# A message-passing kernel of four layers: new orders of the calls on each engine, with the first four and last six iterations written out

## What was changed

All five engines get a new order of calls for the iteration. Iterations 0 to 3 and 31 to 36 are no longer made by that list: each engine has a function `opening` and a function `closing` that name the calls for the groups there in an order of their own (`a0`, `a1`, ... are the first groups, `z0` is the last, `z1` the one before it). The loop keeps 27 iterations. In order of the engines SyncE, TensorE, ScalarE, VectorE and GpSimd the loop's part is this (VectorE's from its second unit on):

```diff
+OPENING, CLOSING = 4, 6
...
-            for i in range(ITERS):
+            for i in range(OPENING, ITERS - CLOSING):
                 iteration(Group(i))
...
             def iteration(i):
-                spill_queries(g2, 0)
-                stack_keys(g2, 0)
+                turn0(g0, 0)
                 stack_queries(g2, 0)
+                turn0(g0, 1)
                 spill_keys(g2, 1)
-                turn0(g0, 0)
-                turn0(g0, 1)
+                spill_queries(g2, 1)
+                load(i.ahead(1), 0)
+                stack_keys(g2, 1)
+                stack_queries(g2, 1)
                 turn1(g1, 0)
                 turn1(g1, 1)
-                spill_queries(g2, 1)
-                stack_keys(g2, 1)
-                stack_queries(g2, 1)
-                load(i.ahead(1), 0)
                 turn2(g3, 0)
-                store(g5, 0)
                 spill_keys(g1, 0)
                 turn2(g3, 1)
+                store(g5, 0)
+                spill_queries(g1, 0)
+                stack_keys(g1, 0)
+            opening()
             iterations(iteration)
+            closing()
...
             def iteration(i):
                 layer2(g4, 1)
                 layer0(g1, 7)
                 weigh_values(g3, 1)
+                scores(g3, 7)
                 layer2(g4, 2)
-                scores(g3, 7)
                 turn_probs(g3, 4)
                 layer2(g4, 3)
+                turn_probs(g3, 5)
                 queries(g2, 1)
                 layer2(g4, 4)
-                turn_probs(g3, 5)
-                values(g2, 0)
+                scores(g2, 0)
                 turn_probs(g3, 6)
-                scores(g2, 0)
                 layer0(g0, 0)
                 turn_probs(g3, 7)
+                scores(g2, 1)
                 weigh_values(g3, 2)
-                scores(g2, 1)
                 weigh_values(g3, 3)
-                values(g2, 1)
+                values(g2, 0)
                 layer0(g0, 1)
                 project_out(g3, 0)
+                scores(g2, 2)
                 layer2(g4, 5)
-                scores(g2, 2)
                 layer0(g0, 2)
                 project_out(g3, 1)
                 layer2(g4, 6)
-                turn_probs(g2, 0)
+                values(g2, 1)
                 layer0(g0, 3)
                 layer2(g4, 7)
                 scores(g2, 3)
+                turn_probs(g2, 0)
+                layer0(g0, 4)
+                scores(g2, 4)
                 keys(g1, 0)
-                layer0(g0, 4)
+                layer0(g0, 5)
+                keys(g1, 1)
                 turn_probs(g2, 1)
-                scores(g2, 4)
+                scores(g2, 5)
+                layer3(g4, 0)
                 queries(g1, 0)
-                keys(g1, 1)
-                layer3(g4, 0)
-                scores(g2, 5)
-                layer0(g0, 5)
+                layer3(g4, 1)
+                layer0(g0, 6)
                 turn_probs(g2, 2)
-                layer3(g4, 1)
                 scores(g2, 6)
-                layer0(g0, 6)
                 layer2(g3, 0)
                 weigh_values(g2, 0)
                 turn_probs(g2, 3)
+            opening()
             iterations(iteration)
+            closing()
...
             def iteration(i):
+                attention_out(g4, 1)
                 norm1(g2, 0)
-                layer0(g1, 0)
-                softmax2(g5, 0)
-                attention_out(g4, 1)
+                layer0(g1, 1)
                 exps(g3, 0)
-                layer0(g1, 1)
+                layer2(g5, 5)
                 exps(g3, 1)
-                layer2(g5, 5)
+                values(g3, 0)
+                layer2(g5, 6)
                 exps(g3, 2)
-                layer2(g5, 6)
-                values(g3, 0)
-                probs_out(g3, 0)
                 layer0(g1, 3)
                 layer2(g5, 7)
                 norm2(g4, 0)
+                layer0(g1, 4)
+                exps(g3, 3)
                 keys(g2, 0)
-                layer0(g1, 4)
-                exps(g3, 3)
+                probs_out(g3, 0)
                 norm3(g5, 0)
+                exps(g3, 4)
                 queries(g2, 0)
-                exps(g3, 4)
+                norm0(g0, 0)
+                probs_out(g3, 2)
+                layer2(g4, 0)
+                exps(g3, 5)
                 keys(g2, 1)
-                probs_out(g3, 2)
-                norm0(g0, 0)
-                layer2(g4, 0)
-                exps(g3, 5)
                 layer2(g4, 1)
                 exps(g3, 6)
                 layer2(g4, 2)
+                probs_out(g3, 4)
                 attention_out(g3, 0)
-                probs_out(g3, 4)
                 layer2(g4, 3)
                 exps(g3, 7)
                 layer2(g4, 4)
+                probs_out(g3, 6)
                 queries(g2, 1)
-                probs_out(g3, 6)
+                layer0(g0, 0)
+                softmax2(g4, 0)
+            opening()
             iterations(iteration)
+            closing()
...
             def iteration(i):
...
+                values(g3, 1)
+                maxima(g3, 4)
+                norm0(g0, 0)
                 keys(g2, 0)
-                values(g3, 1)
-                maxima(g3, 4)
                 invert_sums(g3, 2)
-                norm0(g0, 0)
-                invert_sums(g3, 3)
                 probs_out(g3, 1)
                 layer3(g5, 0)
                 maxima(g3, 5)
+                layer0(g1, 5)
+                invert_sums(g3, 3)
+                invert_sums(g3, 4)
                 queries(g2, 0)
-                layer0(g1, 5)
                 layer3(g5, 1)
-                invert_sums(g3, 4)
+                layer0(g1, 6)
                 maxima(g3, 6)
-                layer0(g1, 6)
                 probs_out(g3, 3)
-                keys(g2, 1)
                 invert_sums(g3, 5)
                 layer0(g1, 7)
+                keys(g2, 1)
+                maxima(g3, 7)
                 invert_sums(g3, 6)
-                maxima(g3, 7)
+                norm1(g1, 0)
+                probs_out(g3, 5)
                 attention_out(g3, 0)
-                norm1(g1, 0)
                 invert_sums(g3, 7)
-                probs_out(g3, 5)
+                maxima(g2, 0)
                 layer2(g4, 0)
-                maxima(g2, 0)
                 probs_out(g3, 7)
                 queries(g2, 1)
                 layer0(g0, 0)
                 maxima(g2, 1)
                 attention_out(g3, 1)
                 weights2(g4, 0)
-                invert_sums(g2, 0)
                 layer0(g0, 1)
                 residual1(g3, 0)
+                invert_sums(g2, 0)
                 maxima(g2, 2)
                 layer0(g0, 2)
+            opening()
             iterations(iteration)
+            closing()
...
             def iteration(i):
                 norm0(g0, 0)
+                normalise_probs(g3, 2)
+                invert_norm(g1, 0)
                 normalise_probs(g3, 3)
-                invert_norm(g1, 0)
-                normalise_probs(g3, 4)
                 split0(g0, 0)
                 split0(g0, 1)
+                normalise_probs(g3, 4)
                 normalise_probs(g3, 5)
                 true_s(g4, 0)
                 normalise_probs(g3, 6)
-                norm1(g1, 0)
                 normalise_probs(g3, 7)
                 negate_max2(g4, 0)
+                norm1(g1, 0)
+                residual3(g5, 0)
                 split1(g1, 0)
                 split1(g1, 1)
-                residual3(g5, 0)
                 normalise_probs(g2, 0)
                 bias(g2, 0)
+                norm2(g3, 0)
                 squares(g0, 0)
-                norm2(g3, 0)
                 normalise_probs(g2, 1)
                 split2(g3, 0)
                 norm3(g4, 0)
                 split2(g3, 1)
-                normalise_probs(g2, 2)
+            opening()
             iterations(iteration)
+            closing()
```

```diff
-                if g.first():
-                    prepare_weights(step)
-                    keep_busy(PV, (5, 5, 2, 2, 3, 1, 3, 40)[step])
-                elif g.n == 1:
-                    keep_busy(PV, (4, 4, 1, 2, 2, 0, 3, 0)[step])
...
-                if g.n == NG - 1:
-                    if step == 0:
-                        pe.wait_ge(R0.drained.sem, R0.drained.at(g, 8))
-                    keep_busy(R0, (2, 2, 2, 3, 24, 2, 0, 20)[step])
...
-                if g.first():
-                    act.wait_ge(const_dve, CONST_SCALES)
-                    high_parts(LATER_SPLITS, const_act)
...
+            @for_group
+            def weights(g, step):
+                if not g.first():
+                    return
+                if step < len(LATER_SPLITS):
+                    _, value, name = LATER_SPLITS[step]
+                    if step == 0:
                         act.wait_ge(weights_loaded, ALL_WEIGHTS)
                         act.wait_ge(first_act, len(FIRST_SPLITS))
                     else:
```

(367 more changed lines are left out.)

663 lines of the change are left out of this document (620 added, 43 removed).

## The program it belongs to

```python
# x: (128, 128, 256) = batches, nodes, features;  adj: (128, 128), symmetric, with ones on the diagonal
def layer0(h, adj, Wq, Wk, Wv):
    rel = adj.T[None] * einsum('bnd,bmd->bnm', h @ Wq.T, h @ Wk.T)
    return einsum('bnm,bmd->bnd', rel / norm(rel, axis=2, keepdims=True), h @ Wv.T)
def layer1(h, adj, ...):             # attention of 8 heads of 32 features, masked by adj
    q, k, v = (split_heads(h @ W + b) for W, b in ...)
    attn = softmax(q @ k.T / sqrt(32) + (1 - adj) * -1e9)
    return (attn @ v) @ Wo + bo
def layer2(h, W, a, beta, adj):      # graph attention by two scores of each node
    h = h @ W
    e = leaky_relu((h @ a1)[:, :, None] + (h @ a2)[:, None, :], 0.2) * adj
    return elu(softmax(e, axis=2) @ h + beta * h)
def layer3(h, adj, b):
    A = adj @ h; C = adj @ h + b[None, :, None]
    return max(relu(A[:, :, None, :] + (C - A)[:, :, :, None]), axis=-1)
for layer in (layer0, layer1, layer2, layer3):
    x = x + layer(maximum(layernorm(x), 0), adj, ...)
```

## Baseline

| | before |
|---|---|
| median of 3 runs | 1312.18 us |
| the profiled execution | 1311.73 us |
| its span in the trace | 1309.9 us |
| TensorE busy | 1195.8 us (91%) |
| ScalarE (ACT) busy | 1109.4 us (85%) |
| VectorE (DVE) busy | 1105.0 us (84%) |
| GpSimd (POOL) busy | 979.7 us (75%) |
| first and last x_bias (one for each of the 32 groups) | 85.3 and 1221.4 us |

### Its profile

The page is one execution under the profiler, slowest core; times in us unless marked ns, Lnnn a source line. Parts: engine busy times, 40 slices in busy tenths (PEclk is TensorE's granted clock), DMA queues, the critical chain, the costliest instruction groups (busy, mean ns, idle before and its releaser), DMA issues.

```text
span 1309.9 us, 33911 instructions
## 1 busy us (share of the span) xinstructions
PE 1195.8 (91%) x10419; PEld 856.4 (65%) x10419; DVE 1105.0 (84%) x4729; ACT 1109.4 (85%) x3673; POOL 979.7 (75%) x1260
## 2 busy tenths in 40 slices
PE   6789999999999999999999999999999999997756
PEld 4456776677667776666676766776677766775532
DVE  3557899999999999999999999999999999988742
ACT  3368999999999999999999999999999999988742
POOL 2458788888888888888878888888878888876531
PEclk9999999999999999999999999999999999999878
DMA  4255555566555565566555555565655655544210
GB/s 127 49 137 145 130 138 139 136 148 162 150 137 136 130 162 136 128 158 162 137 131 136 147 143 140 140 162 148 140 136 127 162 136 131 154 130 130 66 33 32
DMA packets 314212, 172.56 MB, mean 132 GB/s; under 512 B 213296, under 2 KB 297520, under 8 KB 314032
## 3 DMA queue, kind: packets, MB, share of 16 engines
q1 hardware_dynamic: 314032, 170.39, 51.9%
HBM read 69.67 MB, written 50.33 MB: 92 GB/s over the span
## 4 chain that ended last, share of the span: by engine, by line
PE 35%; ACT 34%; DVE 11%; issue 10%; POOL 7%; DMA 2%; SPq 0%; POOLq 0%; ACTq 0%; DVEq 0%
PE R L495 18%; ACT h L730 14%; ACT probs L805 9%; PE PT L583 4%; PE R L636 4%; PE O L495 3%; ACT att L840 3%; DVE att2b L1167 3%; POOL rstd L1300 2%; POOL h_part_high L1314 2%; ACT hp L718 2%; DVE attT_low L1131 2%; PE R L631 1%; DMA hT_low<-h_part_low 1%; ACT q L724 1%
## 5 line engine op out<-in xcount | busy, mean ns | idle before, releaser
L805 ACT ACTIVATE probs<-scores,negmax 128x128 f32<-128x128 f32 x1024 | 396.5, 393 | 47.3 <-DVE negmax L1112 47.2
L1394 POOL TENSOR_TENSOR probs<-probs,rsums 128x512 f32<-128x512 f32 x256 | 267.4, 1045 | 43.0 <-DVE rsums L1122 43.0
L730 ACT ACTIVATE h<-x,shift,rstd 128x256 f32<-128x256 f32 x512 | 264.7, 590 | 32.0 <-POOL shift L1302 32.0
L1112 DVE CUSTOM_DVE_ANT_0 scores<-S,mask 128x128 f32<-128x128 f32 x1024 | 234.3, 285 | 8.0 <-PE S L574 3.1
L1316 POOL TENSOR_TENSOR h_part_low<-h,h_part_high 128x1024 f16<-128x1024 f32 x96 | 205.1, 2137 | 5.5 <-issue 0.2
L805 ACT ACTIVATION_READ_ACCUMULATOR probs<-scores,negmax 128x1 f32 x1024 | 198.3, 194 | 0.0
L1025 DVE BATCH_NORM_STATS2 stats<-x 128x6 f32<-128x256 f32 x512 | 185.2, 414 | 9.4 <-DMA x<-in_x 4.9
L1314 POOL CAST h_part_high<-h 128x1024 f16<-128x1024 f32 x96 | 99.4, 1036 | 92.5 <-ACT h L730 92.5
L583 PE MATMUL PT<-ident,probs 128*128 128x128 f32 x1024 | 157.9, 277 | 5.9 <-POOL probs L1394 3.7
L583 PEld LDWEIGHTS PT<-ident,probs 128*128 128x128 f32 x1024 | 119.4, 144 | 24.6 <-issue 10.6
L1300 POOL TENSOR_TENSOR rstd<-veps,minus_half 128x4 f32<-128x4 f32 x128 | 129.4, 1011 | 0.0
(11 more groups left out here) (184 smaller groups left out, 3614.4 us busy)
## 6 DMA issues: line engine op xcount, KB each, us to landing
k_stack<-k_spill SPq DMA_DIRECT2D x192, 128.0 KB, 2.8
q_stack<-q_spill SPq DMA_DIRECT2D x192, 128.0 KB, 2.9
x<-in_x SPq DMA_DIRECT2D x32, 512.0 KB, 4.4
k_spill<-k SPq DMA_DIRECT2D x64, 256.0 KB, 3.2
q_spill<-q SPq DMA_DIRECT2D x64, 256.0 KB, 2.3
out<-x SPq DMA_DIRECT2D x32, 512.0 KB, 3.2
hT_high<-h_part_high SPq DMA_TRANSPOSE x96, 3.2
hT_low<-h_part_low SPq DMA_TRANSPOSE x96, 3.2
```

What stands on the lines that cost most here:

```text
L730: activation(h[n][:, b, :], x[:, b, :], ACT.Relu, bias=shift[n][:, b:b + 1], scale=rstd[n][:, b:b + 1]).then_inc(h_ready[n].sem, 1)
L805: last = activation(probs[:, u % 4, h, :], scores1[:, u % 2, h, :], ACT.Exp, scale=-1.0, bias=negmax[:, u, h:h + 1], accum_out=sums[:, u, ...
L1112: last = v.tensor_tensor_reduce(scores1[:, u % 2, h, :], S.tensor[:, h * N:(h + 1) * N], mask1[:], -1.0, BIG, ALU.add, ALU.min, negmax[:, ...
L1394: p.tensor_tensor(probs[:, u % 4, :, :], probs[:, u % 4, :, :], rsums[:, u, :].unsqueeze(2).to_broadcast([P, HQ, N]), ALU.mult)\
```

## Timing with the edit

Change in run time: -2.4%.

The kernel after takes 1280.96 us (median of 4 runs, 1279.46 to 1285.37); the kernel before, timed beside it, 1312.24 us. The ratio is 0.9758, 95% interval 0.9744 to 0.9771: 2.4% faster.

What follows compares the result with a forecast made beforehand. The prediction took a chain winding through the engines to set the loop's period, with ScalarE's idle time, 76 us, as the most to win. 1312 - 24 (loop) - 10 (ends) = 1278 us, 8 times in 10 between 1248 and 1304.

Steps and rivals of the forecast that it cites:

- The loop's term: Loop: of 1.4 us off the chain per iteration, 0.9 us is won, 27 x 0.9 = 24 us.
- the prediction's chain: Loop: last transposed probabilities, ScalarE, softmax of layer 2, weights on VectorE, TensorE and back set the period of 37.0 us.
- The room for transfers: Loop: a transposed h took 4.61 us on the chain; its consumers (keys) now stand one step later; no separate gain given.
- The ends' term: Opening and end: flat orders without the empty slots, and filler matmuls spread through them, give some 10 us.
- The way to the other side: Loop: layer 1's norm leaves 2 us later, TensorE waits for keys, 0.6 us more per iteration; 1322 us; slower 0.10.

## Review

### Why the prediction was right in its time and wrong in its sum

The change took the kernel from 1312.2 to 1281.0 us. The cause is not one call but three stretches put in order: written-out ends that give 17.8 us (9.3 us up to the fourth group, 8.5 us behind the 29th, in the two profiles) and a loop that is 0.63 us shorter per iteration, 14.7 us over the 25 iterations between. In the loop TensorE works 35.5 us per iteration before and after; what shrank is its idle time, from 1.5 to 0.9 us, as two waits for VectorE went, one of 0.6 us for the weights of layer 2 and one of 0.8 us for the keys' lower part, and shorter ones came. With the new loop lists alone, and the ends left to them, the kernel took 1314.1 us and gained nothing, since the first groups lost 15.6 us; so the opening of its own, with its order, weights and fillers, is what turns the loop's gain into time. The forecast of 1278 us lay 3 us off by luck: two mis-sized terms nearly cancelled.

- **The loop's term was too large.** It was to win 0.9 us per iteration, 24 us over 27 iterations; the trace shows 37.02 going to 36.39 us, 0.63 us, which makes 17 us over 27 (14.7 us measured over 25, three of which were longer).
- **The reason given for it was half of it.** The step said that moving the normalisation of layer 1 on ScalarE behind the softmax of layer 2 takes 1.4 us off the chain that sets the period. In the new lists the place matters as said: with that normalisation, and its small steps on GpSimd, put back, the period is 37.91 us, and the old chain returns. But moved alone in the old lists it made the kernel slower, 1419.1 us with a period of 40.8, and 39.65 in some iterations: GpSimd waited 5.0 us for the normalised h with everything behind it, and in the longer iterations TensorE's granted clock fell to 0.50 (1.2 GHz) for some 2 us as well. With GpSimd's gain instructions moved into the wait the period was 37.42 us. With the small steps of layer 2's normalisation also ahead of the squares it was 37.14 us, and TensorE waited 0.5 us for a product of layer 0 whose copy on ScalarE now stood behind the normalisation and a unit of the softmax's exps. In that kernel the wait for the weights of layer 2 was gone, but the 0.8 us for the keys was still there, and it went with the new lists. So the prediction's chain was one of two waits. That TensorE's new order of keys and queries removes the second is read from the lists and the waits, and not shown by a run of its own; which further moves win the rest down to 36.39 us was not tried.
- **The limit of the new loop was not foreseen.** The chain now lies on TensorE for most of 20.7 us of each 36.4 us, and TensorE is busy 390.6 of 400 us. The prediction took ScalarE's idle time, 2.8 us per iteration or 76 us, as the most to be had. The rows that it read had a tighter bound: TensorE was busy 383.9 of 400 us, which leaves 1.5 us per iteration, 40 us over 27. The Trainium skill, in "Perfetto Trace Analysis" under "Optimization Strategies", says to work on what blocks the critical path so that the matmul engine keeps going; this loop's trace agrees, with TensorE's wait of 0.6 us per iteration for the weights of layer 2 gone.
- **The room for transfers brought nothing that shows.** The change was to give the transfers that transpose h more time. Of those 25 iterations three are 0.7 to 0.8 us longer in the kernel after (37.12, 37.19 and 37.17 us), and in the one before three are 0.1 to 0.75 us longer (37.77, 37.37 and 37.12). Each of the six has a slow transfer of a transposed h on the chain: 4.90, 4.98 and 4.95 us after, 4.61, 4.21 and 3.96 us before. Some iterations of the usual length have one too, the longest 4.70 us.
- **The ends' term was too small.** 10 us were forecast, 17.8 measured (by estimate some 1.3 us of it from the loop's two other iterations). At the end the step was right in kind: without 92 of the 150 filler matmuls that the closing holds the kernel took 1288.2 us, and 6.35 of the 8.4 us gained behind the last x_bias were gone, with the granted clock at 0.50 in a stretch of 10 us where TensorE was busy 4.1. The kernel before had 55 fillers there, so the prediction's first sentence, that each engine keeps its instructions, holds but for the fillers. The Trainium skill says in "TensorE: Matmul & The Clock Gate", under "What's actually happening", that the clock gate's default is throttled and that activity releases it; the trace agrees, with a granted clock of 0.50 and a pair of layer 3's matmuls at 2.09 us where the fillers were gone, and 1.00 and 0.9 to 1.1 us where they stood.
- **The opening was hardly priced.** There the preparation of the later weights no longer stands in one piece ahead of layer 0 of the second group: VectorE's first work for that group's layer 0 (t_low, the lower part of a product) starts at 46.9 us and not at 55.6, and the first keys at 55.8 and not 64.3 us. With the preparation put back into one piece the kernel took 1284.6 us, 3.6 us more, with intervals that overlap; in its profile, the slowest of its runs, the fourth x_bias came 6.85 us later. The rest of the opening's 9.3 us lies in the other calls there and the fillers, 55 in place of 77; which of them was not tried.
- **The way to the other side** (the later normalisation delays its split, the transfer and the keys, so that TensorE waits) is real for the call alone, but by another path: GpSimd's list holds up ScalarE's next normalisation and the keys' copy behind it, TensorE's wait for them goes from 0.8 to 1.6 us, and the iteration is 2.6 us longer, or 3.7 us where the clock falls, and not the 0.6 us named. The new order of GpSimd's calls is part of what keeps it away.

### What to carry to other kernels

Where engines run fixed lists, one call taken off the chain can be worth nothing, or cost time as here, until the engine that takes its result next has its list changed as well: follow the moved result through every list, and take the next chain's length from the trace before pricing the move. Bound the gain of a new order by the idle time of the busiest engine (here TensorE's 1.5 us per iteration), and list what it waits for: each of those waits is a candidate. A loop order that is best once all stages are full can be a bad one for the first groups; price the opening and the end separately. Fillers at the end are worth their place where matmuls are sparse and stand on the chain: here 92 of them gave back 6 to 7 us.

### What was not expected of the hardware

The transposing DMA takes 3.2 us in the median but at times up to 5.2 us before and 5.0 us after, and the loop iterations with a case of over 4.5 us of hT_low (the lower part of a transposed h) on the chain (4.61 us before; 4.90, 4.98 and 4.95 us after) were 0.7 to 0.8 us longer than the others. The same list of instructions ran in iterations of 40.75 and 39.65 us in the kernel with the normalisation moved alone, as the granted clock fell to 0.50 after a wait of 1.6 us in some iterations and stayed at 1.00 after the same wait in others. GpSimd's power of four values per partition (rstd) takes 1.0 us, nearly as long as the multiplication of 512 values per partition (1.04 us), and it stands on the chain of both kernels that GpSimd limits, the one with the normalisation moved alone and the one with the gain instructions moved too.
